# Ranking edges in one pass, plain transfers for blank tiles, a block table spread by TensorE and an earlier release of row loads, in a six-stage graph network kernel

## The chip, the cores and the metric

The kernel runs on one core of a Trainium2 chip. The metric is the device time of one execution in microseconds, as the median of several runs. One program does the whole computation, from the raw edge list to the last normalised node table.

## What is computed

There are 3125 nodes with 16 features, 100000 edges sorted by destination, and 16 attributes per edge. Four layers follow each other; each adds its result to the node table and normalises every row.

```python
edge_index = jnp.stack([src, dst])
x = _layernorm(x + _L0_gnn_ref(x, edge_index, edge_attr_16, ...))   # three edge-conditioned convolutions, mean
x = _layernorm(x + _L1_gnn_ref(x, edge_index, edge_attr_16, ...))   # one more, with a two-layer edge network
x = _layernorm(x + _L2_gnn_ref(x, edge_index))                      # x[col][col] summed by row
x = _layernorm(x + _L3_gnn_ref(x, src, dst))                        # degree-normalised sum
```

An edge-conditioned convolution makes a 16 by 16 matrix from each edge's attributes, multiplies it with the source node's row, and sums the products by destination. That gives six passes over the edges: three in the first layer, one in each of the others. They are called stages 0 to 5 here (`ph` in the code); "the fifth stage" is `ph == 4`, which gathers by destination and sums by source.

## The kernel before

**Ranking (lines 746 to 811).** The 100000 edges lie in 128 lanes of 784. VectorE finds the block of each edge's source node (25 blocks of 125 nodes, lines 763 to 770). For each block it compares (L772, `same`), counts along the lane (the scan of L773), keeps the lane's last count as a column of `hist` (L774), and copies the running count into `pos` where the mask is set (L775). TensorE adds the counts over lanes (lines 1210 and 1211). A second pass over the 25 masks (L791) adds each block's base to `pos`. Lines 793 to 802 then work out which positions of the padded edge list stay empty, 35 columns of them, and lines 805 to 811 turn positions into row numbers of the DRAM table `rec_d`.

**Records (lines 548 to 570, 601 to 632, 815 to 863, 1224 to 1259).** GpSimd first scatters 35 columns of blank rows (L559) and then 782 columns of records of 1232 bytes (L569), each by one indirect DMA. A record holds the edge's attributes in three bf16 parts, its node numbers and its 16 by 16 matrix for stage 3. ScalarE and VectorE split the attributes (`form_chunk`, `records`), TensorE and ScalarE make the matrices, VectorE adds the bias (L860). This goes in chunks of 8 columns through four slots of the buffer `rec`, half a chunk at a time; `rec` shares its memory with `same`. GpSimd waits for both halves' semaphores (`s_rec`, `s_wrec`). The weights are split into three bf16 parts before that (lines 827 to 837), and SP copies the parts into `wstack` (lines 413 to 417).

**Tables (lines 424 to 451, 864 to 942, 1260 to 1267).** When all records are in DRAM, SP reads the node numbers back in sorted order. VectorE makes block numbers, TensorE turns them, VectorE finds the lowest block of each tile of 128 edges (`low`) and the widest span. These 7 columns and one column go to DRAM and come back spread over all partitions (`lowr`, `spans`; lines 437 to 443). From them follow the tables of addresses (`calls`, `last_calls`) and of relative places (`dlt`, `key`, `dplace`). Two turned tables go to DRAM (`place_d`, `dplace_d`) to be read as rows later.

**Stages.** Each stage runs 204 groups of 4 tiles in 51 turns of 4, software-pipelined by hand in `step` functions for each engine. SP's queue issues loads and stores in the order of its program. In the fifth stage SP loads a group's row table into one of four buffers (`load`, L514 to L518), VectorE compares it with the partition numbers (L1062, semaphore `s_oht`) and makes the source masks (L1076), TensorE picks rows (L1335, semaphore `s_tx`) and sums them (L1364), ScalarE copies in between (L718). TensorE's sequencer reads 16 addresses for each pair of groups from `last_calls` (L1437). The wait that the change touches is

```python
sp.wait_ge(s_tx, NG * 4 + g - UN + 1)
sp.dma_start(rrow[:, u, :], dplaces[bass.ds(g, 1), :].to_broadcast([P, GE])).then_inc(s_er[u], 16)
```

Of the kernel before, what the change touches and what calls it, by code (L numbers as in the profile page):

```python
# [52 lines left out]
PADDED = NT * P - E  # L53
PADS = -(-PADDED // P)
RANKED = 832
assert PER + PADS <= RANKED and NC % SLOTS == 2 and 0 < OVER and FULL // CK == NC - 1
# [4 lines left out]
CW = 4 * P + PADS + 8  # L61
# [10 lines left out]
def gnn_kernel(nc, x, src, dst, dst_n, ea, wcat, bias3, rows, wroot, w2, consts, iota_h, out):  # L72
# [4 lines left out]
    with ctx:  # L77
# [10 lines left out]
        rec_d = nc.dram_tensor("rec_d", [NG * GE, RECW // 2], fp32).ap()  # L88
# [4 lines left out]
        low_d = nc.dram_tensor("low_d", [NCH, P], fp32).ap()  # L93
        span_d = nc.dram_tensor("span_d", [1, P], fp32).ap()
# [8 lines left out]
        column = cst[:, 4 * P:4 * P + PADS]  # L103
        diag = cst[:, 4 * P + PADS:4 * P + PADS + 8]
# [20 lines left out]
        tmp_i, tmp2_i = (ints[0:LANES, RANKED * k:RANKED * k + PER + PADS] for k in (2, 3))  # L125
# [12 lines left out]
        pos_all = dplace_x[:, 0:PER + PADS]  # L138
# [7 lines left out]
        pos_i = sb("pos_i", [LANES, PER + PADS + HALF], i32)  # L146
# [111 lines left out]
        s_blank, s_pads = sem("s_blank"), sem("s_pads")  # L258
# [6 lines left out]
        s_turn, s_low, s_lowd = sem("s_turn"), sem("s_low"), sem("s_lowd")  # L265
# [118 lines left out]
        def _(sp):  # L384
# [17 lines left out]
            sp.wait_ge(s_clear, 1)  # L402
            sp.dma_start(X[0:BN, 0:ACC], x.rearrange("(a b) f -> b a f", b=BN)).then_inc(s_x, 16)
            sp.dma_start(X0[0:BN, :], x.rearrange("(a b) f -> b a f", b=BN)).then_inc(s_x, 16)
            sp.dma_start(dstn_i[0:BN, :], dst_n).then_inc(s_x, 16)
# [5 lines left out]
            for a in range(8):  # L411
                sp.dma_start(wrep[F * a:F * a + F, :, :], wroot).then_inc(s_w, 16)
            sp.wait_ge(s_wparts, 1)
# [10 lines left out]
            sp.wait_ge(s_pads, 16 * PADS)  # L424
# [7 lines left out]
            def records(u, i, s):  # L432
# [4 lines left out]
            sp.wait_ge(s_low, 1)  # L437
# [3 lines left out]
            sp.dma_start(lowr[:], low_d.rearrange("c p -> (c p)").unsqueeze(0).to_broadcast([P, NCH * P]))\  # L441
              .then_inc(s_lows, 16)
            sp.dma_start(spans[:], span_d.to_broadcast([P, P])).then_inc(s_lows, 16)

            for k, (turned, d) in enumerate(((turned_b[:], place_d), (turned_i[:], dplace_d))):
# [5 lines left out]
            sp.wait_ge(s_dird, 64)  # L451
# [97 lines left out]
        def _(pool):  # L549
# [47 lines left out]
        def _(act):  # L597
# [31 lines left out]

            act.wait_ge(s_ones, 1)  # L630
# [98 lines left out]
        def _(dve):  # L729
# [18 lines left out]
            V.memset(starts[:], 0)  # L748
            V.memset(sources[:], 0)
            V.memset(homes[:], 0)  # L750
            V.memset(calls[:], 0)
            V.memset(last_calls[:], 0)
            V.memset(zeros[:], 0.0)
            V.memset(X[:], 0.0)
            V.memset(X0[:], 0.0).then_inc(s_clear, 1)
            V.memset(Rr[:], 0.0)
            V.memset(low[:], 0.0)
            V.memset(high[:], 0.0)
            V.memset(pos_i[:, PER + PADS:], 0)
# [17 lines left out]
            dve.wait_ge(s_cst, 32)  # L777
            V.tensor_copy(iota_k[:].rearrange("p (j c) -> p j c", c=P),
# [751 lines left out]
```

## Time and profile before

| | us |
|---|---|
| median of 3 runs | 4209.34 |
| lowest and highest | 4202.73, 4210.49 |
| the profiled execution | 4215.64 |
| its span in the profile | 4213.8 |

| engine | busy, share of the span |
|---|---|
| TensorE (PE) | 66% |
| VectorE (DVE) | 65% |
| ScalarE (ACT) | 43% |
| GpSimd (POOL) | 67% |

The page of the profile gives each engine's busy time, the chain of waits that ended last, and the costliest groups of instructions. The trace behind it can be asked for the same by stretch of time. Times are microseconds from the start of the span. "Issue" is time in which an engine waited for nothing that the profile shows; PEq, SPq and so on are the sequencers of engines, PEld the weight loads of TensorE. Shares of busy time are averages over stages with different limits.

### The profile page before, as it was taken

How to read it: one execution, taken by the hardware profiler on the slowest of the kernel's cores; microseconds unless marked ns; L12 is line 12 of the kernel's file. 1: busy time of each engine (PE TensorE's matmuls, PEld its weight loads, DVE VectorE, ACT ScalarE, POOL GpSimd, SP SyncE). 2: the span in 40 equal slices, each digit the busy share in tenths (PEclk: the TensorE clock that was granted, in tenths of full speed). 3: DMA queues.
4: the chain of work that ended last, by engine and by line, in shares of the span. 5: the costliest groups of instructions: out<-in, count | busy, mean ns of one | idle time of the engine just before them, and what ended most of it. 6: DMA issues, size and time to landing. Idle time of an engine off the chain costs nothing.

```text
span 4213.8 us, 104774 instructions
## 1 busy us (share of the span) xinstructions
PE 2771.6 (66%) x25643; PEld 2119.9 (50%) x25651; DVE 2750.2 (65%) x4634; ACT 1799.0 (43%) x4371; POOL 2838.0 (67%) x2481
## 2 busy tenths in 40 slices
PE   0388888888804777776777767777545452676564
PEld 0266666666603655554555545555333331566343
DVE  9533333333307999997878867887688874888554
ACT  0133343333403766765666656666322221444000
POOL 0477777777714888887999979999799995000000
PEclk9999999999955555555555555555555555555555
DMA  1233333333364777775555545555699993333564
GB/s 30 80 131 131 132 132 131 131 132 131 129 34 132 214 206 205 209 206 155 158 163 157 163 123 163 158 161 160 187 320 322 320 321 89 80 87 86 175 194 138
DMA packets 744796, 671.55 MB, mean 159 GB/s; under 512 B 286862, under 2 KB 639499, under 8 KB 744716
## 3 DMA queue, kind: packets, MB, share of 16 engines
q1 hardware_dynamic: 704716, 541.63, 45.1%
q0 software_dynamic: 40000, 128.96, 8.4%
q8 instruction: 38, 0.62, 0.1%
q14 instruction: 42, 0.34, 0.0%
HBM read 460.39 MB, written 209.72 MB: 159 GB/s over the span
## 4 chain that ended last, share of the span: by engine, by line
POOL 45%; issue 30%; DVE 10%; PE 7%; DMA 4%; SPq 2%; POOLq 1%; ACT 1%; DVEq 0%; ACTq 0%
POOL work L544 28%; POOL rec_d L569 16%; DMA rowbuf<-dplace_d 3%; PE acc L1364 3%; SPq L428 1%; DVE key L773 1%; DVE H L972 1%; DVE work L999 1%; DVE work L1076 1%; DVE early L1062 1%; POOL Rr L593 1%; PE W L1322 1%; POOLq L580 1%; DVE dplace L791 1%; DVE dplace L775 1%
## 5 line engine op out<-in xcount | busy, mean ns | idle before, releaser
L544 POOL TENSOR_TENSOR work<-work,xg 128x512 f32<-128x512 f32 x1632 | 2019.5, 1309 | 309.9 <-ACT work L640 281.9
L972 DVE TENSOR_REDUCE H<-work 128x64 f32<-128x1024 f32 x816 | 999.6, 1225 | 267.1 <-POOL work L544 253.8
L569 POOL DMA_INDIRECT rec_d<-work,pos_i x782 | 751.6, 961 | 238.4 <-issue 238.0
L1364 PE MATMUL acc<-work,ohd 128*128 128x147 bf16 x4080 | 693.8, 325 | 138.4 <-DVE work L1014 122.3
L1308 PE MATMUL TX<-T,early 128*128 x9792 | 490.3, 177 | 435.3 <-ACT xg L681 224.5
L1308 PEld LDWEIGHTS TX<-T,early 128*128 128x128 bf16 x9792 | 407.0, 108 | 602.7 <-ACT xg L681 283.1
L640 ACT ACTIVATE work<-W 128x512 f32<-128x512 f32 x1224 | 666.8, 604 | 37.5 <-PE W L1357 24.1
L1357 PE MATMUL W<-wstack,early 99*128 99x256 bf16 x2448 | 617.2, 407 | 3.0 <-ACT work L640 2.9
L1364 PEld LDWEIGHTS acc<-work,ohd 128*128 128x128 bf16 x4080 | 469.9, 140 | 257.0 <-issue 186.7
L659 ACT ACTIVATE work<-acc 128x384 bf16<-128x384 f32 x408 | 213.7, 524 | 496.9 <-DVE acc L987 496.9
L1247 PE MATMUL acc<-w2s,early 128*128 128x256 f32 x1568 | 382.1, 387 | 10.5 <-DVE work L860 4.1
L1247 PE MATMUL W<-w2s,early 128*128 128x256 f32 x1568 | 372.4, 380 | 0.0
L860 DVE TENSOR_TENSOR work<-acc,b2r 128x512 f32<-128x512 f32 x196 | 135.6, 692 | 322.1 <-PE acc L1247 322.1
L1247 PEld LDWEIGHTS acc<-w2s,early 128*128 128x128 f32 x1568 | 291.5, 191 | 84.1 <-ACT early L628 27.6
L1247 PEld LDWEIGHTS W<-w2s,early 128*128 128x128 f32 x1568 | 298.6, 191 | 49.4 <-ACT early L628 0.3
L1357 PEld LDWEIGHTS W<-wstack,early 99*128 99x128 bf16 x2448 | 261.9, 127 | 80.8 <-ACT xg L681 3.0
L607 ACT ACTIVATE work<-ea_in 128x384 bf16<-128x384 f32 x98 | 51.2, 523 | 566.1 <-DMA rec_d<-work,pos_i 431.9
L987 DVE TENSOR_TENSOR acc<-H,dlt 128x384 f32<-128x384 f32 x408 | 231.1, 566 | 81.1 <-DVE work L1014 78.9
L666 ACT ACTIVATE work<-acc 128x384 bf16<-128x384 f32 x408 | 211.2, 518 | 126.1 <-DVE acc L1008 114.5
L680 ACT ACTIVATE early<-TX 104x512 bf16<-104x512 bf16 x204 | 121.8, 597 | 328.9 <-PE TX L1308 315.0
L818 DVE TENSOR_TENSOR ea_r<-ea_in,work 128x128 f32<-128x128 f32 x98 | 28.6, 292 | 320.8 <-ACT work L607 320.8
L1008 DVE TENSOR_TENSOR acc<-acc,work 128x384 f32<-128x384 f32 x408 | 226.6, 555 | 2.2 <-ACT work L659 1.7
(229 smaller groups left out, 3370.5 us busy)
## 6 DMA issues: line engine op xcount, KB each, us to landing
early<-gathers_d SPq DMA_DIRECT2D x408, 256.0 KB, 2.7
ohd<-ohd_d SPq DMA_DIRECT2D x816, 128.0 KB, 2.5
work<-rec_d SPq DMA_DIRECT2D x204, 512.0 KB, 4.7
gathers_d<-early SPq DMA_DIRECT2D x204, 256.0 KB, 4.0
early<-gathers_d SPq DMA_DIRECT2D x408, 128.0 KB, 2.9
rowbuf<-place_d SPq DMA_DIRECT2D x204, 128.0 KB, 3.9
ohd_d<-ohd SPq DMA_DIRECT2D x204, 128.0 KB, 3.7
rowbuf<-dplace_d SPq DMA_DIRECT2D x204, 128.0 KB, 2.9
```

The costliest lines, as they stand in the source:

```text
L544: return eng.tensor_tensor(w, w, xi, ALU.mult)
L569: pool.indirect_dma_start(rec_d, bass.IndirectOffsetOnAxis(pos_i[0:m, k:k + 1], 0), rec32[0:m, r, k % CK, :], None).then_inc(s_sc[r], 16)
L640: nc.scalar.activation(wr[:, u, 2 * b:2 * b + 2, :].rearrange("p q w -> p (q w)"), W[b][:], ACT.Relu).then_inc(s_wr, 1)
L659: nc.scalar.activation(halves(out)[:, :, 0:F], m3f, ACT.Copy)\
L666: nc.scalar.activation(halves(m3[:, k - 1:k + 1, :, :, :])[:, :, F:2 * F], m3f, ACT.Copy).then_inc(s_mmid, 1)
L972: V.tensor_reduce(msg[:, u, :, :], wr[:, u, :, :].rearrange("p q (o i) -> p q o i", o=F), AX, ALU.add)\
L987: V.tensor_tensor(m3f.rearrange("p (t j) f -> p t j f", j=FAST), m.to_broadcast([P, 2 * GT, FAST, F]), dlt[:, tiles, :].unsqueeze(3).to_br ...
L1008: V.tensor_tensor(m3f, m3f, pair_of(m3, k)[:, :, 0:F], ALU.subtract).then_inc(s_r1, 1)
L1247: last = T.matmul(o, hs[:, at.q % 2, k, P * s:P * s + P], w2s[:, k, :], start=(k == 0), stop=(k == 1))
L1308: last = T.matmul(x_out()[:, F * q:F * q + F], rows, tables[PIECES * q + c], start=(c == 0), stop=(c == PIECES - 1), skip_group_check=True)
L1357: last = T.matmul(W[q // 2][:, HID * (q % 2):HID * (q % 2) + HID], gathers[0:KS, slot(t, u), 1, P * q:P * q + P], wstack[:, HID * ph:HID * ...
L1364: return T.matmul(out, one_hots, x, start=False, stop=False, skip_group_check=True)
```

## The change

Ranking: VectorE makes all 25 masks first. ScalarE sums each mask along the lane into `hist` (an activation with an accumulated output). VectorE meanwhile clears X and X0 and other buffers, splits the weights and makes `wdiag`, all of which stood before or after the ranking. The base of each block is found, and one pass of 25 scans, each starting from the block's base, with a predicated copy each, gives the final positions; within it the first chunk's records are begun in that part of `work` whose masks have been used.

Blank rows: SP fills whole turns at the end of `rec_d`, the rest of one turn, and for each of the 25 blocks its last tile, whose number VectorE works out (`last_i`) and SP loads into registers; a block without edges gets a tile beyond the list. GpSimd waits for all of these (`s_blank`) and then scatters the records. The loads of weights go ahead of those of X on SP's queue.

Tables: VectorE multiplies the identity by each column of `low` and by `span`, and TensorE multiplies by ones, which spreads them over all partitions in PSUM. The order of the table operations is changed, so that `dplace` comes first and `key` and `dlt` last; the store of `dplace_d` goes behind stage 0.

Fifth stage: the load of a row table waits for VectorE's comparison of the buffer's last content instead of TensorE's matmuls with it.

```diff
+FILLED = FULL
+FILLS = 16 * (IT - -(-FILLED // (UN * GT)) + 1 + NB)
...
-        rec_d = nc.dram_tensor("rec_d", [NG * GE, RECW // 2], fp32).ap()
+        rec_d = nc.dram_tensor("rec_d", [(NG + 2 * UN) * GE, RECW // 2], fp32).ap()
...
+            tile_recs = rec_d.rearrange("(i p t) c -> i t p c", p=P, t=UN * GT)
+            whole = -(-FILLED // (UN * GT))
+            sp.wait_ge(s_zero, 3)
+            for i in range(whole, IT):
+                sp.dma_start(turn_recs[i], blank[:].unsqueeze(1).to_broadcast([P, UN * GT, RECW // 2])).then_inc(s_blank, 16)
+            n = whole * UN * GT - FILLED
+            sp.dma_start(tile_recs[whole - 1, UN * GT - n:].rearrange("t p c -> p t c"),
+                         blank[:].unsqueeze(1).to_broadcast([P, n, RECW // 2])).then_inc(s_blank, 16)
             sp.wait_ge(s_wparts, 1)
...
+            sp.wait_ge(s_blank, FILLS - 16 * NB)
+            sp.wait_ge(s_last, 1)
+            for a in range(0, NB, 5):
+                turn, tile = (nc.values_load_multi_w_load_instructions(
+                    last_i[0:1, k, a:a + 5], engines=[mybir.EngineType.SP], min_val=0, max_val=(IT + 1, UN * GT - 1)[k],
+                    skip_runtime_bounds_check_because="tiles are numbered below that")[1] for k in range(2))
+                for k in range(5):
+                    sp.dma_start(tile_recs[bass.ds(turn[k], 1), bass.ds(tile[k], 1), :, :].rearrange("i t p c -> (i t p) c"),
+                                 blank[:]).then_inc(s_blank, 16)
...
-            sp.dma_start(low_d.rearrange("c p -> p c"), low[:], allow_slow_non_contiguous=True).then_inc(s_lowd, 16)
-            sp.dma_start(span_d.rearrange("a p -> p a"), span[:], allow_slow_non_contiguous=True).then_inc(s_lowd, 16)
-            sp.wait_ge(s_lowd, 32)
...
+            keep_places(0, turned_b[:], place_d)
...
-                    sp.wait_ge(s_tx, NG * 4 + g - UN + 1)
+                    sp.wait_ge(s_oht, NG + g - UN + 1)
...
             turns(sp, first_phase, RING)
+            keep_places(1, turned_i[:], dplace_d)
...
-            for j in range(PADS):
-                m = min(P, PADDED - P * j)
-                pool.indirect_dma_start(rec_d, bass.IndirectOffsetOnAxis(pos_i[0:m, PER + j:PER + j + 1], 0),
-                                        blank[0:m, :], None).then_inc(s_pads, 16)
-
+            pool.wait_ge(s_blank, FILLS)
...
                 act.wait_ge(s_ein[r], 16 * (at.turn + 1))
+                if isinstance(at.turn, int) and at.turn == 0 and r > 0:
+                    act.wait_ge(s_ones, 2)
...
+            for a in range(NB):
+                act.wait_ge(s_same, a + 1)
+                if a:
+                    act.wait_ge(s_hist, a)
+                nc.scalar.activation(count[:], same[:, a, :], ACT.Copy, accum_out=hist[:, a:a + 1]).then_inc(s_hist, 1)
...
             for a in range(NB):
-                link(V.tensor_scalar(same[:, a, :], blk[:], float(a), None, ALU.is_equal))
-                link(V.tensor_tensor_scan(count[:], same[:, a, :], same[:, a, :], 0.0, ALU.add, ALU.max))
-                V.tensor_copy(hist[:, a:a + 1], count[:, PER - 1:PER])
-                link(V.copy_predicated(pos[:], same[:, a, :].bitcast(i16), count[:]))
-            V.tensor_copy(grp[:], hist[:]).then_inc(s_hist, 1)
+                V.tensor_scalar(same[:, a, :], blk[:], float(a), None, ALU.is_equal).then_inc(s_same, 1)
+
+            V.memset(X[:], 0.0)
+            V.memset(X0[:], 0.0).then_inc(s_clear, 1)
+            dve.wait_ge(s_w, 13 * 16)
...
-            for a in range(NB):
-                link(V.scalar_tensor_tensor(pos[:], same[:, a, :], base[:, a:a + 1], pos[:], ALU.mult, ALU.add))
...
+            dve.wait_ge(s_same, NB)
+            early_rec = -(-CK * RECW // PER)
+            for a in range(NB):
+                link(V.tensor_tensor_scan(count[:], same[:, a, :], same[:, a, :], base[:, a:a + 1], ALU.add, ALU.max))
+                link(V.copy_predicated(pos[:], same[:, a, :].bitcast(i16), count[:]))
+                if a == early_rec:
+                    V.memset(rec[:, 0, :, KO:KO + 4], 1.0).then_inc(s_ones, 1)
+                if a == early_rec + 1:
+                    records(Batch(0, 0))
...
+            for c in range(NCH):
+                V.tensor_scalar(lowr[:, P * c:P * c + P], ident, low[:, c:c + 1], None, ALU.mult)
+            V.tensor_scalar(spans[:], ident, span[:, 0:1], None, ALU.mult).then_inc(s_low, 1)
...
+            dve.wait_ge(s_lows, 1)
+            link(V.tensor_reduce(far[:], TX[:, 0:P], AX, ALU.max))
...
-            link(V.tensor_tensor(key[:], dblk[:], lowr[:, 0:NT], ALU.subtract))
-            link(V.scalar_tensor_tensor(key[:], key[:], float(KEY), splace[:], ALU.mult, ALU.add))
...
+            dve.wait_ge(s_rel, 1)
+            link(V.scalar_tensor_tensor(rel[:, 0:NT], lowr[:, 0:NT], -float(P), tab[:, 0, :], ALU.mult, ALU.add))
+            link(V.tensor_tensor(dblk[:], dblk[:], lowr[:, 0:NT], ALU.subtract))
+            link(V.scalar_tensor_tensor(key[:], dblk[:], float(KEY), splace[:], ALU.mult, ALU.add))
...
+            pe.wait_ge(s_low, 1)
+            T.matmul(W[0][:], ones[:], lowr[:, 0:BANK], start=True, stop=True)
+            T.matmul(W[1][:, 0:NCH * P - BANK], ones[:], lowr[:, BANK:], start=True, stop=True)
+            T.matmul(TX[:, 0:P], ones[:], spans[:], start=True, stop=True).then_inc(s_lows, 1)
             pe.wait_ge(s_rel, 1)
```

## Rows read from the trace of the kernel before

**Rows 1.** The page's chain that ended last: shares of the span by line.
```profile
POOL work L544 28%; POOL rec_d L569 16%; DMA rowbuf<-dplace_d 3%; PE acc L1364 3%; SPq L428 1%; DVE key L773 1%; DVE H L972 1%; DVE work L999 1%; DVE work L1076 1%; DVE early L1062 1%; POOL Rr L593 1%; PE W L1322 1%; POOLq L580 1%; DVE dplace L791 1%; DVE dplace L775 1%
```

**Rows 2.** Busy time by stretch: node loads, record scatter, tables, fifth stage.
```profile
core 0: us, PE busy (x) PEld busy (x) DVE busy (x) ACT busy (x) POOL busy (x), PEclk, DMA share, GB/s
10.00:18.00 8.00, 0.00 (x0) 0.00 (x0) 7.69 (x11) 0.00 (x0) 0.00 (x0) 1.00 0.48 44
190.00:1181.00 991.00, 847.31 (x4192) 661.20 (x4192) 312.31 (x666) 378.01 (x760) 752.00 (x783) 0.98 0.36 131
1257.00:1313.00 56.00, 10.45 (x66) 7.94 (x67) 29.17 (x52) 1.75 (x5) 0.00 (x0) 0.53 0.19 37
3590.00:3900.00 310.00, 215.18 (x3268) 194.12 (x3266) 254.91 (x1019) 145.01 (x408) 0.00 (x0) 0.54 0.34 88
```

**Rows 3.** Timeline of POOL: start, length, what, idle before and its releaser.
```profile
143.97 1.15 POOL L559 DMA_INDIRECT rec_d<-blank,pos_i  x1 [142.67 <-DVE pos_i L811]
...
190.66 0.97 POOL L569 DMA_INDIRECT rec_d<-work,pos_i  x1 [0.30 <-issue]
```

**Rows 4.** Timeline of DVE in the table stage.
```profile
1268.41 0.16 DVE L894 TENSOR_REDUCE span<-high 128x1 f32<-128x7 f32 x1
...
1282.56 0.28 DVE L900 TENSOR_REDUCE far<-spans 128x1 f32<-128x128 f32 x1 [12.87 <-DMA spans<-span_d]
...
1308.95 0.35 DVE L953 TENSOR_SCALAR early<-rowbuf,cst 128x512 bf16<-128x512 bf16 x1 [6.47 <-DMA rowbuf<-place_d]
```

**Rows 5.** DMA issues of the first 30 us: count, size, us to landing.
```profile
ints<-in_dst SPq DMA_DIRECT2D x1, 392.0 KB, 3.7
```

**Rows 6.** Timeline of DVE from 0 to 160 us.
```profile
10.00 0.57 DVE L765 TENSOR_SCALAR ints<-ints 128x784 int32<-128x784 int32 x1
...
15.03 0.57 DVE L772 TENSOR_SCALAR work<-blk 128x784 bf16<-128x784 f32 x1
15.64 1.79 DVE L773 TENSOR_TENSOR_SCAN key<-work 128x784 f32<-128x784 bf16 x1
...
17.53 1.02 DVE L775 COPY_PREDICATED dplace<-work,key 128x784 f32<-128x784 int16 x1
...
107.25 26.74 DVE L791 SCALAR_TENSOR_TENSOR dplace<-work,base,dplace 128x784 f32<-128x784 bf16 x25
...
138.47 0.58 DVE L805 CAST pos_i<-dplace 128x819 int32<-128x819 f32 x1
...
144.72 0.88 DVE L829 CAST early<-early 16x1024 bf16<-16x1024 f32 x1
...
153.59 0.42 DVE L843 CAST T<-X 128x512 bf16<-128x512 f32 x1
...
155.84 0.29 DVE L818 TENSOR_TENSOR ea_r<-ea_in,work 128x128 f32<-128x128 f32 x1
```

**Rows 7.** Groups of 3590 to 3900: count, busy us, mean ns, idle before.
```profile
L1076 DVE TENSOR_SCALAR work<-iota_k,key 128x384 bf16<-128x384 int16 x816 | 204.6, 314 | 10.1 <-PE acc L1364 7.0
```

**Rows 8.** Timeline of ACT, PE and DVE around the first half chunk.
```profile
143.19 0.52 ACT L607 ACTIVATE work<-ea_in 128x384 bf16<-128x384 f32 x1 [134.26 <-DVE work L813]
...
161.51 0.60 ACT L621 ACTIVATE early<-TX 99x512 bf16<-99x512 bf16 x1 [4.94 <-PE TX L1229]
...
164.55 3.78 PE L1247 MATMUL W<-w2s,early 128*128 128x256 f32 x8
...
168.55 2.02 PE L1247 MATMUL W<-w2s,early 128*128 128x256 f32 x8
...
170.61 0.69 DVE L860 TENSOR_TENSOR work<-W,b2r 128x512 f32<-128x512 f32 x1 [1.54 <-PE W L1247]
```

**Rows 9.** Line 1437 from 3695 to 3719: ns min, median, max; first, last start.
```profile
L1437 PEldq TENSOR_LOAD <-last_calls x8: 1102/1104/1112, 3696.1 to 3717.4; - x8
```

**Rows 10.** The chain of waits from 3700 to 3712: start, length, what.
```profile
3707.76 0.35 DVE early L1062
...
3709.74 0.42 PE TX L1335 x2
```

More of the change, by code:

```diff
@@ L102, in gnn_kernel @@
         iota = cst[:, 3 * P:4 * P]
-        column = cst[:, 4 * P:4 * P + PADS]
-        diag = cst[:, 4 * P + PADS:4 * P + PADS + 8]
+        column = cst[:, 4 * P:4 * P + PLACES]
+        diag = cst[:, 4 * P + PLACES:4 * P + PLACES + 8]
         identb = sb("identb", [P, P], bf16)
@@ L145, in gnn_kernel @@
         free = sb("free", [LANES, NB], fp32)
-        pos_i = sb("pos_i", [LANES, PER + PADS + HALF], i32)
+        pos_i = sb("pos_i", [LANES, PER], i32)
+        last_f = sb("last_f", [1, NB], fp32)
+        last_i = sb("last_i", [1, 2, NB], i32)
         ea_in = sb("ea_in", [LANES, SLOTS, CK, F], fp32)
@@ L422, in _ @@
                 ea_load(c, c % SLOTS, c - SLOTS + 1)
-            sp.wait_ge(s_pads, 16 * PADS)
+            sp.wait_ge(s_blank, FILLS)
             for r in range(SLOTS):
@@ L747, in _ @@
             V.memset(ones[:], 1.0)
[L748 to L759, printed above, removed]
             link(V.memset(dplace_x[:], 0.0))
@@ L771, in _ @@
             for a in range(NB):
-                link(V.tensor_scalar(same[:, a, :], blk[:], float(a), None, ALU.is_equal))
-                link(V.tensor_tensor_scan(count[:], same[:, a, :], same[:, a, :], 0.0, ALU.add, ALU.max))
-                V.tensor_copy(hist[:, a:a + 1], count[:, PER - 1:PER])
-                link(V.copy_predicated(pos[:], same[:, a, :].bitcast(i16), count[:]))
-            V.tensor_copy(grp[:], hist[:]).then_inc(s_hist, 1)
+                V.tensor_scalar(same[:, a, :], blk[:], float(a), None, ALU.is_equal).then_inc(s_same, 1)
+            V.memset(X[:], 0.0)
+            V.memset(X0[:], 0.0).then_inc(s_clear, 1)
+            dve.wait_ge(s_w, 13 * 16)
+            for v, p in ((wc, wpart), (bw, bpart)):
+                link(V.tensor_copy(p[:, 0, :], v[:]))
+                link(V.tensor_tensor(v[:], v[:], p[:, 0, :], ALU.subtract))
+                link(V.tensor_copy(p[:, 1, :], v[:]))
+                link(V.tensor_tensor(p[:, 2, :], v[:], p[:, 1, :], ALU.subtract))
             dve.wait_ge(s_cst, 32)
+            for k in range(4):
+                last = V.tensor_tensor(wdiag[:, k, :, :], wrep[:, k, :].unsqueeze(1).to_broadcast([P, 8, F]),
+                                       diag.unsqueeze(2).to_broadcast([P, 8, F]), ALU.mult)
+            last.then_inc(s_wparts, 1)
             V.tensor_copy(iota_k[:].rearrange("p (j c) -> p j c", c=P),
                           iota_i[:, 0:FAST * KEY].rearrange("p (j c) -> p j c", c=KEY)[:, :, 0:P])
+            for v in (starts, sources, homes, calls, last_calls):
+                V.memset(v[:], 0)
+            for v in (zeros, Rr, low, high):
+                V.memset(v[:], 0.0)
             dve.wait_ge(s_pre, 1)
@@ L914, in _ @@
             link(V.tensor_tensor(h, h, bits_i[:], ALU.add))
-            link(V.tensor_scalar(dblk[:], dblk[:], near[:, 0:1], None, ALU.mult))
-            link(V.scalar_tensor_tensor(dplace[:], dblk[:], -float(P), tab[:, 0, :], ALU.mult, ALU.add))
-            link(V.tensor_tensor(key[:], dblk[:], lowr[:, 0:NT], ALU.subtract))
-            link(V.scalar_tensor_tensor(key[:], key[:], float(KEY), splace[:], ALU.mult, ALU.add))
-            link(V.tensor_copy(iota_p, iota))
-            V.tensor_copy(span[:], far[:]).then_inc(s_rel, 1)
-            dve.wait_ge(s_rel, 1)
-            dve.wait_ge(s_wstack, 16 * (len(WSTACK) + PIECES))
-            V.memset(gathers[:, :, 1, :], 0.0)
-            link(V.tensor_tensor(dblk[:], dblk[:], lowr[:, 0:NT], ALU.subtract))
-            for j in range(FAST):
-                V.tensor_scalar(dlt[:, :, j], dblk[:], float(j), None, ALU.is_equal)
             V.tensor_copy(calls[:, :, :, 2 * GT:],
@@ L942, in _ @@
             last.then_inc(s_dir, 1)
+            dve.wait_ge(s_rel, 1)
+            link(V.scalar_tensor_tensor(rel[:, 0:NT], lowr[:, 0:NT], -float(P), tab[:, 0, :], ALU.mult, ALU.add))
+            link(V.tensor_tensor(dblk[:], dblk[:], lowr[:, 0:NT], ALU.subtract))
+            link(V.scalar_tensor_tensor(key[:], dblk[:], float(KEY), splace[:], ALU.mult, ALU.add))
+            for j in range(FAST):
+                last = V.tensor_scalar(dlt[:, :, j], dblk[:], float(j), None, ALU.is_equal)
+            link(last)
             def turn_places(t, u):
```

101 lines of the change are left out of this document (40 added, 61 removed).

## The prediction, made before the changed kernel was run

> **What bounds the kernel now.** I read the chain of waits first, for its lines [rows 1], then busy time by stage [rows 2], then the engines' own timelines in the three places that the diff touches. GpSimd (POOL) owns most of the time: its products (L544) and its record scatter (L569) are 44% of the chain. The products are not touched. The scatter runs 990 us at a fixed pace: one instruction of 0.97 us and 0.30 us to issue [rows 3], 782 times, 1.267 us each, and POOL waits for nothing else there. So the scatter cannot be made shorter by this change; it can only begin earlier. It now begins at 190.66 [rows 3]. Three waits are open to the change: 0 to 190.66, in which VectorE (DVE) ranks the edges and POOL then scatters 35 blank rows' worth; the table stage 1257 to 1313, where DVE is busy 29 of 56 us [rows 2] and idles 12.87 and 6.47 us for DMAs [rows 4]; and the fifth stage, 3590 to 3900.
>
> A change of 0.2% is 8.4 us here; less than that a measurement does not tell from none.
>
> **Part 1, the way to the first record scatter.** Before: ranking ends and POOL starts its 35 blank scatters at 143.97, which end at 190.66; these 46.7 us hide the splitting of the weights and the first chunk's matrices. After, POOL has no blanks, so that hidden work must come earlier or lies bare. I rebuild the time line.
>
> The edge tables land about 5.0 us in: SP issues the second at some 1.3, and it takes 3.7 [rows 5]. Twelve memsets no longer stand ahead. Six operations follow (10.00 to 15.03 [rows 6]): 10.0. Then 25 comparisons of 0.57 in a row, with no wait between them. Linked they took 0.60 each, 15.0. In the fifth stage 816 unlinked ones of 0.314 are busy 204.6 us and not 256.2 [rows 7], so each starts 0.06 before the other's end; I take 0.51, 12.8, which gives 22.8. The Trainium skill, page "VectorE: DVE Perf Modes", section "The DRAIN you can't avoid", says the next operation does not start before the pipe is empty and that leaving out semaphores gains nothing; by that the sum would be 14.3 and everything below 1.5 us later. The row speaks against it.
>
> Then the filler that was elsewhere: the moved memsets (all that stood ahead of 10.00, less a start of 0.9 and the 0.8 of dplace, so about 8.2), weight splits and diagonals (144.72 to 153.59, 8.9 [rows 6]), one copy of 0.3: 17.4, at 40.2. Beside it ScalarE (ACT) sums the 25 masks. No row has an accumulating ACT pass of 784 columns; the nearest is 0.60 for 512 [rows 8]. Scaled by length that is 0.92, and 25 make 23.0, from 10.6 to 33.6, and TensorE's two small products about 1.2 more: under the filler, so free. Lower bound of its cost: nothing, for DVE has the filler anyway. Upper bound: twice the row, 1.84 each, 46 us, to 57.8, 17.6 us bare. I take the row and 0.
>
> Some 14 operations on 25 columns, 0.2 each, make 3.1 (this includes the six new ones for the blank tiles' numbers): 43.3. Now the one pass: scan from 15.64 to just before 17.53 and predicated copy 1.02 [rows 6]; with the one-column copy (0.07) and the comparison gone 2.88 a block, 72.0 for 25. The scan now begins from a column of SBUF instead of 0.0; no row shows that, and I give it nothing (0.1 us more each would be 2.5). The early chunk inside the loop costs 1.2. At 116.5. What is removed: 26.74 of second pass (L791) and the 4.5 of blank places up to 138.47 [rows 6]. The tail, from 138.47 to ACT's first chunk at 143.19 [rows 6, 8], is 4.7: rows written and ACT released at 121.2, against 143.2. This is the visible part, 22 us.
>
> From there POOL waits for the first half chunk's matrices. ACT may form chunk 1 only after the second memset, and everything of ACT behind it (the transposed copies) waits too; DVE first splits the node table (153.59 to 155.84, 2.3 [rows 6]). With ACT's two copies this is some 3.0: 124.2. From ACT's transposed copy to the end of the second addition took 161.51 to 171.30 [rows 8], 9.8: POOL starts at 134.0. Before, the same work was done at 171.3 and POOL was still busy with blanks. Gain 190.66 - 134.0 = 56.7, of which I take 56.
>
> The blank tiles themselves are SP's. Three fills of 2048, 2048 and 384 rows and 25 tiles of 128 rows of 1232 bytes are 9.5 MB. SP issues them behind the weights and the moved node loads (which need s_clear, about 23, and then some 10 us of issuing): from about 35. The scatter moves 131 GB/s at a DMA share of 0.36 [rows 2], so full engines give about 360 GB/s, 26 us. The ten register loads cost at most 1.1 each [rows 9], the 25 issues about 0.5. All landed by about 90 to 100. Behind these waits on SP stand the loads of edge attributes for chunk 4 and later, wanted from about 146, and the nine pieces of the weight stack, wanted at 124. So free, with 35 us of cover; beyond that each us costs one.
>
> **Part 2, the table stage.** Before, from L894 (1268.41) DVE needs to 1308.95 to the first one-hot [rows 4]. The trip through DRAM is the first idle, 12.87. In its place come 8 short multiplications by the identity (1.4) and three products of 1024 columns in all; at the lower pace 1024 fp32 columns cost 3.8 (eight passes of 256 columns, 3.78 [rows 8]), at the higher 2.0. The copies of turned_b and the memset and copy that move into this place (2.5) cover all but 0.2. So 12.9 - 1.6 = 11.3. The second idle, 6.47, was the store of dplace and the first group's loads; the loads now start after the first store only, some 15 us ahead of need, and what is left is the register load and branch, about 1.0: 5.5. One operation of key (1.0) and a copy go. Sum 17.5. Bounds: 13 if the products run slow and late, 19.3 if both idles go whole. The store of dplace moves behind the first stage's last stores on SP: two DMAs and a landing, about 3 us, covered by the node update, which keeps TensorE off the next stage's loads for over 10 us; without that cover 3 us.
>
> **Part 3, the fifth stage.** The chain of waits there runs through the load of each row table, and one would take off all of it. It is not what sets the pace. Counted from the stage's first, group 80's comparison is at 3707.76 to 3708.11 and its matmuls start at 3709.74 [rows 10], 1.6 us after their table was ready. What TensorE waits for is its own sequencer: one load of 16 registers per pair takes 1.104, and the eight shown are 3.04 apart [rows 9], which is 310 us over 102 pairs [rows 2]; the rest of each 3.04 is address arithmetic and issue. The earlier load makes the table wait longer. Gain 0 to 5 for the first groups; I take 1.
>
> **Sum.** 56 + 17.5 + 1 = 74.5. Against the profiled execution, 4215.6, this gives 4141; that execution is 6.3 us above the median of the three runs, and from the median 4209.3 it gives 4135.
>
> **Rivals.** *The row loads do set the pace* in the fifth stage. For it: the chain names them. Then DVE is next, busy 254.9 of 310 [rows 2], and 55 us more go: 4080. Against it: the 1.6 us by which the table is early [rows 10]. Chance 0.07.
>
> *TensorE stays at its lower clock for the first chunks.* Eight passes took 3.78 after the idle time and 2.02 next [rows 8]; over the whole scatter the granted clock is 0.98, the 2.4 GHz level [rows 2]. Before, POOL had 30 us of blanks while the first chunks were made; now it wants a half chunk each 5.07 us from the first one on, and at the lower clock one takes about 8. Some 20 us of that cost 4 halves of 3, less what is ready: about 8 to 12, 4145. The Trainium skill, page "TensorE: Matmul & The Clock Gate", Part 1, has the low clock as the default, which activity lifts, at a time that differs from run to run; by that this can differ between runs. Chance 0.07.
>
> *Blank tiles come late*, the case that is slower. POOL's whole scatter now stands behind one wait on all 28 transfers. If their rows moved no faster than the 64-byte rows of the node loads, 44 GB/s [rows 2], 9.5 MB would take 215 us and POOL would start near 250, 116 late: 4250. It decides from a landing at about 208 us on, which is 46 GB/s. Against it: rows of the same 1232 bytes move at 131 GB/s at a third of the share. Chance 0.04.
>
> *The ranking is not shorter*, because ACT's sums take twice the row: 17 us given back, 4152, within the range; chance 0.05.
>
> **Numbers.** Forecast 0.74, the rivals as above, 0.03 for what I do not see. Range: gain up to 56 + 19 + 5 and 10 for the spread of runs, 4120; down to 56 - 17.6 + 13 = 51, 4158. Left out are the fast rival, the slow one and the unseen, 0.14. Faster by over 0.2%: 0.95; slower: 0.04.
>
> **What would show it.** First record scatter at 134 and not 191, the scatter's length unchanged near 990; scan and predicated copy 25 times and no L791; all blanks landed before 100. First one-hot about 40 - 17 = 23 us after the reduction of span. The fifth stage as long as before, within 5 us, its register loads still 3.0 apart. Wrong if POOL's first record scatter waits on s_blank, if ACT's sums run past 45 us, or if the fifth stage falls under 300.

## The result, and the profile after

The changed kernel takes 4140.65 us (median of 4 runs, 4135.46 to 4141.97) against 4206.03 (4 runs, 4202.36 to 4210.49). The ratio is 0.9842, with a 95% interval of 0.9825 to 0.9859: 59 to 74 us faster. The profiled execution took 4135.46 us, with a span of 4133.4; the profiled one of before had a span of 4213.8. Between these two executions the gain is 80.4, and it is taken apart below; between the medians it is 65.4. Nearly all of the difference is the spread of runs: the profiled execution of before lies 9.6 above its median, and that of after, the lowest of its four, 5.2 below.

The page's chain of the changed kernel, shares of the span by line, answers to [rows 1]:

```profile
POOL work L558 29%; POOL rec_d L579 16%; PE acc L1376 4%; DVE work L1084 2%; SPq L446 1%; DVE key L830 1%; PE TX L1347 1%; DVE H L980 1%; DVE early L1070 1%; DVE work L1007 1%; POOL Rr L603 1%; PE W L1334 1%; DVE dplace L831 1%; POOLq L590 1%; PE H L1347 1%
```

The row loads (`rowbuf<-dplace_d`, 3% before) have left the chain. TensorE's sums (L1376) and VectorE's masks (L1084) of the same stage stand in their place, and the stage is as long as before (380.0 us against 380.7, below). A line that leaves the chain is not yet time gained.

GpSimd's timeline, as in [rows 3], and what it waited for up to 1200 us (total, times, longest):

```profile
134.75 1.15 POOL L579 DMA_INDIRECT rec_d<-work,pos_i  x1 [133.46 <-DVE work L867]
136.21 0.96 POOL L579 DMA_INDIRECT rec_d<-work,pos_i  x1 [0.31 <-issue]
...
POOL rec_d L579 <- issue: 237.7, 780, 0.3
```

The first record scatter starts at 134.75 and not at 190.66; the matrices of the first half chunk (L867) release it, not the blanks. The pace is the old one, 1.27 us.

The way there, from the timeline of all engines:

```profile
10.38 12.02 DVE L777 TENSOR_SCALAR work<-blk 128x784 bf16<-128x784 f32 x25
10.98 0.86 ACT L646 ACTIVATE key<-work 128x784 f32<-128x784 bf16 x1 [2.29 <-DVE work L777]
11.74 0.19 ACT L646 ACTIVATION_READ_ACCUMULATOR key<-work 128x1 f32 x1
...
36.73 0.19 ACT L646 ACTIVATION_READ_ACCUMULATOR key<-work 128x1 f32 x1
37.06 0.59 PE L1218 MATMUL W<-hist,cst 128*128 128x25 f32 x2 [37.06 <-ACT key L646]
39.25 0.16 DVE L801 COPY total<-W 128x25 f32<-128x25 f32 x1
...
42.07 1.85 DVE L830 TENSOR_TENSOR_SCAN key<-work,base 128x784 f32<-128x784 bf16 x1
...
120.25 0.98 DVE L843 TENSOR_TENSOR pos_i<-ints 128x784 int32<-128x784 int32 x1
121.43 0.52 ACT L619 ACTIVATE work<-ea_in 128x384 bf16<-128x384 f32 x1 [52.05 <-DVE work L844]
124.09 0.58 ACT L633 ACTIVATE early<-TX 99x512 bf16<-99x512 bf16 x1
127.11 3.78 PE L1255 MATMUL W<-w2s,early 128*128 128x256 f32 x8
131.11 1.94 PE L1255 MATMUL W<-w2s,early 128*128 128x256 f32 x8
133.08 0.69 DVE L867 TENSOR_TENSOR work<-W,b2r 128x512 f32<-128x512 f32 x1 [1.46 <-PE W L1255]
```

And the blank tiles: SP's 25 issues, and the wait of GpSimd's sequencer for all blanks (duration in ns, then its start):

```profile
56.28 24.02 SPq L434 DMA_DIRECT2D rec_d<-blank  x25
```

```profile
L575 POOLq EVENT_SEMAPHORE  x1: 12038/12038/12038, 69.7 to 69.7; - x1
```

That wait ends at 69.7 + 12.0 = 81.7, which is when the last blank has landed.

VectorE in the table stage, to be read beside [rows 4]:

```profile
1199.74 0.58 DVE L872 CAST ints<-tabs 128x816 int32<-128x816 f32 x1 [89.75 <-DMA tabs<-rec_d]
...
1210.19 0.16 DVE L901 TENSOR_REDUCE span<-high 128x1 f32<-128x7 f32 x1
...
1215.53 0.29 DVE L913 TENSOR_REDUCE far<-TX 128x1 f32<-128x128 f32 x1
...
1233.43 1.14 DVE L961 TENSOR_SCALAR early<-rowbuf,cst 128x512 bf16<-128x512 bf16 x4 [1.04 <-issue]
```

From the reduction of `span` (L901) to the first one-hot (the comparison of L961, which makes masks of zeros and ones and begins stage 0): 23.2 us, before 40.5. Both long idles are gone.

The ends of stages, from the timelines of VectorE and TensorE. Kernel before (the tables' arrival; TensorE's closing product of stage 0; VectorE reading the sums of the fourth stage and the counts of the fifth):

```profile
1257.96 0.59 DVE L865 CAST ints<-tabs 128x816 int32<-128x816 f32 x1 [90.85 <-DMA tabs<-rec_d]
1941.82 1.06 PE L1278 MATMUL acc<-zeros 128*128 128x512 bf16 x2 [3.49 <-issue]
3521.37 0.77 DVE L1124 COPY Yw<-acc 128x384 f32<-128x384 f32 x2 [6.86 <-PE acc L1278]
3902.10 0.18 DVE L1132 TENSOR_SCALAR cnt<-acc 128x25 f32<-128x25 f32 x1 [8.23 <-PE acc L1278]
```

The changed kernel, the same three places:

```profile
1864.35 1.04 PE L1290 MATMUL acc<-zeros 128*128 128x512 bf16 x2 [8.12 <-issue]
3442.05 0.77 DVE L1132 COPY Yw<-acc 128x384 f32<-128x384 f32 x2 [6.68 <-PE acc L1290]
3822.04 0.18 DVE L1140 TENSOR_SCALAR cnt<-acc 128x25 f32<-128x25 f32 x1 [8.74 <-PE acc L1290]
```

| stretch | before | after | gain |
|---|---|---|---|
| to the first record scatter | 190.66 | 134.75 | 55.91 |
| from there to the tables' arrival | 1067.30 | 1064.99 | 2.31 |
| to the first one-hot | 50.99 | 33.69 | 17.30 |
| to the closing product of stage 0 | 632.87 | 630.92 | 1.95 |
| to the sums of the fourth stage | 1579.55 | 1577.70 | 1.85 |
| the fifth stage, to its counts | 380.73 | 379.99 | 0.74 |
| the rest of the span | 311.70 | 311.36 | 0.34 |

One thing in these rows was not foreseen: behind its last sum of stage 0 TensorE waits 8.12 us, for which the trace names no releaser; before it was 3.49. Taken by itself, this gives 4.6 us back.

The fifth stage in the changed kernel: busy time of its groups (columns as in [rows 2]), the longest wait of VectorE there, and TensorE's register loads (count: duration in ns, least, median, most):

```profile
3510.00:3820.00 310.00, 214.08 (x3268) 192.97 (x3268) 249.54 (x1021) 144.83 (x408) 0.00 (x0) 0.55 0.37 88
```

```profile
DVE work L1084 <- PE acc L1376: 53.7, 96, 1.2
```

```profile
L1449 PEldq TENSOR_LOAD <-last_calls x20: 1102/1106/1120, 3600.8 to 3658.1; - x20
```

And VectorE's longest wait in the same stage of the kernel before, from 3590 to 3900:

```profile
DVE early L1062 <- DMA rowbuf<-dplace_d: 36.7, 88, 1.3
```

VectorE used to wait 36.7 us for its row tables; now it waits 53.7 us for TensorE's sums to free a buffer.

### The profile page after: what moved, and what is told of

The parts are those of the page before. It is cut to its first block, busy times and chain, and to the rows that moved or that the text cites. A ratio compares the mean times of both kernels' runs of the same rounds, so it can differ in the third digit from the quotient of the medians.

```text
span 4133.4 us, 104869 instructions
## 1 busy us (share of the span) xinstructions
PE 2772.6 (67%) x25649; PEld 2120.1 (51%) x25657; DVE 2706.2 (65%) x4587; ACT 1821.7 (44%) x4421; POOL 2799.2 (68%) x2446
## 4 chain that ended last, share of the span: by engine, by line
POOL 46%; issue 31%; DVE 10%; PE 8%; SPq 1%; POOLq 1%; DMA 1%; ACT 1%; DVEq 1%; ACTq 0%
POOL work L558 29%; POOL rec_d L579 16%; PE acc L1376 4%; DVE work L1084 2%; SPq L446 1%; DVE key L830 1%; PE TX L1347 1%; DVE H L980 1%; DVE early L1070 1%; DVE work L1007 1%; POOL Rr L603 1%; PE W L1334 1%; DVE dplace L831 1%; POOLq L590 1%; PE H L1347 1%
## 5 line engine op out<-in xcount | busy, mean ns | idle before, releaser
L1376 PE MATMUL acc<-work,ohd 128*128 128x147 bf16 x4080 | 693.8, 325 | 138.0 <-DVE work L1022 121.3
L657 ACT ACTIVATE work<-W 128x512 f32<-128x512 f32 x1224 | 666.7, 603 | 37.5 <-PE W L1369 24.2
L1376 PEld LDWEIGHTS acc<-work,ohd 128*128 128x128 bf16 x4080 | 469.5, 140 | 256.6 <-issue 186.2
L867 DVE TENSOR_TENSOR work<-acc,b2r 128x512 f32<-128x512 f32 x196 | 135.6, 692 | 319.8 <-PE acc L1255 319.8
L1084 DVE TENSOR_SCALAR work<-iota_k,key 128x384 bf16<-128x384 int16 x816 | 204.9, 314 | 53.8 <-PE acc L1376 53.7
```

What stands on the lines that cost most here:

```text
L657: nc.scalar.activation(wr[:, u, 2 * b:2 * b + 2, :].rearrange("p q w -> p (q w)"), W[b][:], ACT.Relu).then_inc(s_wr, 1)
L1084: last = V.tensor_scalar(oh4[:, u, q, 0:w * P], iota_k[:, 0:w * P], key[:, bass.ds(m * GT + q, 1)], None, ALU.is_equal)
L1376: return T.matmul(out, one_hots, x, start=False, stop=False, skip_group_check=True)
```

## Experiments

All are edits of the changed kernel. Times are medians, ratios go against the kernel before on the same chip.

**The old wait in the fifth stage, alone.**

```diff
-                    sp.wait_ge(s_oht, NG + g - UN + 1)
+                    sp.wait_ge(s_tx, NG * 4 + g - UN + 1)
```

> Only the wait of the row loads in the fifth stage is put back. The fifth stage is measured from VectorE's first copy of the fourth stage's sums to its read of the fifth stage's counts: 380.7 us in the kernel before, 380.0 in the changed one. Theory (TensorE's sequencer sets the pace, the early load only lets tables wait longer): 380 to 382, the time as that of the changed kernel within 2 us. Rival (the row loads set the pace, as the chain of the kernel before had it): 20 to 55 us more, about 4160 to 4195.

4139.1 us, ratio 0.9823 (0.9806 to 0.9839). VectorE's two reads at the ends of the fourth and fifth stage:

```profile
3446.61 0.77 DVE L1132 COPY Yw<-acc 128x384 f32<-128x384 f32 x2 [6.65 <-PE acc L1290]
3827.45 0.18 DVE L1140 TENSOR_SCALAR cnt<-acc 128x25 f32<-128x25 f32 x1 [8.91 <-PE acc L1290]
```

The stage takes 380.84, 0.85 more. `DMA rowbuf<-dplace_d 3%` is back in its chain, and worth less than 1 us. Single executions do not tell even that from nothing: in five versions below that leave this stage alone, with the early load, it takes 379.7 to 380.7 (383.0 and 383.4 in two more, whose TensorE program is moved by 115 instructions). The rival is out.

**Constant addresses in the fifth stage**, so that TensorE's sequencer neither loads registers nor works out addresses; then the same with the old wait.

```diff
-                    if u % 2 == 0:
-                        regs[0] = nc.values_load_multi_w_load_instructions(
-                            last_calls[0:1, bass.ds(t.i, 1), u // 2, :]
...
+                    regs[0] = [2 * PIECES * F * (q % 4) for q in range(2 * GT)] + [3 * SLOT * (q % 4) for q in range(2 * GT)]
```

> TensorE's addresses in the fifth stage are constants: no load of 16 registers per pair of groups and no address arithmetic, while every matmul, comparison and load stays (the sums go to wrong places, since the block numbers are left out). Theory (sequencer sets the pace): a pair comes down from 3.04 us towards VectorE's 2.45 (250 us busy over 102 pairs), the stage from 380 to 320 to 340, the time to 4080 to 4100. Rival 1 (row loads set the pace): 380, no change. Rival 2 (the loop VectorE's masks, TensorE's sums, masks sets it, and the sequencer is only the 0.25 to 0.7 us of issue in the chain): some 350 to 360.

> Constant addresses as in the run before it, and the old wait of the row loads as well (block numbers of the fifth stage left out again). It tells what the earlier load is worth once the sequencer is out of the way. Theory: the buffer of four tables still has more than a load's 3.1 us of lead, so the stage is as in the run with constant addresses alone, within 5 us. Rival (the loads are next in line): the stage is 15 us or more longer than with constant addresses alone.

4071.82 us (0.9668, 0.9652 to 0.9684) and 4073.15 (0.9668, 0.9651 to 0.9685). With constant addresses alone, the two reads and the busy time of the stage:

```profile
3446.60 0.77 DVE L1132 COPY Yw<-acc 128x384 f32<-128x384 f32 x2 [6.57 <-PE acc L1290]
3761.27 0.18 DVE L1140 TENSOR_SCALAR cnt<-acc 128x25 f32<-128x25 f32 x1 [5.96 <-PE acc L1290]
```

```profile
3510.00:3755.00 245.00, 150.17 (x3244) 127.28 (x3245) 242.52 (x1023) 144.45 (x407) 0.07 (x1) 0.98 0.41 107
```

The stage takes 314.67, 65.3 less, and VectorE is busy 242.5 of 245 us: it is the next bound. More went than the theory had. The granted clock rose too, from 0.55 to 0.98, from mostly 1.2 GHz to nearly always 2.4, and TensorE's busy time fell from 214 to 150 us; how much of the 65.3 came by way of the clock is not parted. With the old wait as well:

```profile
3443.06 0.77 DVE L1132 COPY Yw<-acc 128x384 f32<-128x384 f32 x2 [6.56 <-PE acc L1290]
3759.88 0.18 DVE L1140 TENSOR_SCALAR cnt<-acc 128x25 f32<-128x25 f32 x1 [6.43 <-PE acc L1290]
```

316.82, 2.2 more. Even with the sequencer out of the way the earlier load is worth 2 us.

**Which part of the sequencer's work?** First the load kept and its values unused (the line of constants above, behind the load); then one load of 32 registers for two pairs.

> Fifth stage: TensorE still loads 16 registers for each pair, but its addresses are constants, as in the run with constant addresses (block numbers of the fifth stage left out). It parts the 65 us which that run took off. Theory (the load of 1.1 us is the main part): the stage stays at 345 us or more, its loads 2.8 to 3.0 us apart. Rival (the address arithmetic, spread between the products, is the main part): 330 or less.

> Fifth stage: TensorE loads 32 addresses once for two pairs of groups instead of 16 for each pair. A load of 16 takes 1.104 us in the trace. Theory (the sequencer sets the pace, and constant addresses took 65 us off): what one load of 32 takes less than two of 16 comes off, 51 times: between 0 (2.2 us) and 28 us (1.65, if half of a load is fixed cost), the stage 352 to 380. Rival (TensorE's queue runs dry during the longer load, so that the uncovered part of it is as long as that of two): 380 or more.

With the values unused the time was 4068.97 us (0.9665, 0.9651 to 0.968) and the stage 314.8, but no register load is in its trace: it left out what it was to keep and only repeats the run above. What load and arithmetic are worth stays unparted. Their sizes are in the trace of the changed kernel: from 3600 to 3660 the 20 register loads shown above take 22 us of TensorE's sequencer, and the address operations (L1284; the run with constant addresses has none) some 10 us.

```profile
L1284 PEldq FUSED_REGOPS  x160: 42/62/79, 3600.0 to 3660.0; - x160
```

One load of 32 gave 4135.37 us (0.9823, 0.9807 to 0.984); its loads, and the busy time of the stage:

```profile
L1449 PEldq TENSOR_LOAD <-last_calls x10: 2127/2130/2132, 3603.3 to 3657.1; - x10
```

```profile
3509.00:3819.00 310.00, 196.33 (x3268) 176.91 (x3268) 245.24 (x1020) 144.53 (x408) 0.00 (x0) 0.70 0.34 89
```

A load of 32 takes 2.130, two of 16 take 2.212: going from 16 to 32 saves next to nothing, and the stage (380.2) gains nothing. That is where the theory's range ends and the rival's begins, so this run does not tell them apart. The clock rose here too, to 0.70, and TensorE was busy 196 us instead of 214 without a shorter stage. So the clock alone does not set the pace.

**Blank turns written five more times**, each time behind a wait for the last.

```diff
...
+            for i in [i for _ in range(AGAIN) for i in range(whole, IT)]:
+                if i == whole:
+                    again += 1
+                    sp.wait_ge(s_blank, FILLS - 16 * (IT - whole) * (AGAIN + 1 - again))
+                sp.dma_start(turn_recs[i], blank[:].unsqueeze(1).to_broadcast([P, UN * GT, RECW // 2])).then_inc(s_blank, 16)
```

> SP writes the two whole blank turns five more times behind the 25 blank tiles, each time after the last has landed, and GpSimd waits for all. In the changed kernel the last blank lands at 81.8 us and the first record scatter starts at 134.8. Five times 5 MB at about 330 GB/s and 2 us of landing are some 85 us: landed at about 167. Theory (52 us of cover, then each us costs one): the first scatter starts at 168, about 33 us later, time about 4173. Rival 1 (blanks cost from the first us): 85 us later. Rival 2 (GpSimd is held by something else, or the record scatters overtake): no change.

4183.5 us, ratio 0.9935 (0.9919 to 0.9952). GpSimd's sequencer waits for the blanks, and its first scatter:

```profile
L582 POOLq EVENT_SEMAPHORE  x1: 108676/108676/108676, 69.5 to 69.5; - x1
```

```profile
179.17 1.15 POOL L586 DMA_INDIRECT rec_d<-work,pos_i  x1 [177.88 <-issue]
```

The last blank lands at 69.5 + 108.7 = 178.2, 96.5 us later (19.3 a round, not 17), and the scatter starts 44.4 later. The difference, 52.1, is the cover. The time is 44 above that of the first experiment, on the same chip. Theory confirmed; the rate was mis-sized.

**Each mask summed twice by ScalarE.**

> ScalarE sums each of the 25 masks twice, the second result being the one used. In the changed kernel the sums run from 10.98 to 36.92, 1.04 us each, VectorE's filler ends at 39.25, so 2.3 us less TensorE's 1.1 are spare. Theory: sums end at 63, VectorE takes the totals at 64 instead of 39.25, everything behind moves by 25 us: first record scatter at 159, time about 4165. Rival (sums hidden beside other work whatever they take): no change. Rival (the blank tiles or the matrices set the start): less than 10 us.

4157.75 us, ratio 0.9878 (0.9862 to 0.9895). VectorE's read of the totals, and the first scatter:

```profile
62.35 0.18 DVE L803 COPY total<-W 128x25 f32<-128x25 f32 x1 [23.30 <-PE W L1221]
...
157.74 1.15 POOL L579 DMA_INDIRECT rec_d<-work,pos_i  x1 [156.44 <-DVE work L869]
```

ScalarE's last sum ends at 61.15, 24.2 later, the totals come 23.1 later, the scatter 23.0. The 1.1 between is the room that the sums had before the filler ended; past it every microsecond of them costs one. Expected were 25.

**The spread through DRAM again**, with the new order and the late store kept.

```diff
-            pe.wait_ge(s_low, 1)
-            T.matmul(W[0][:], ones[:], lowr[:, 0:BANK], start=True, stop=True)
...
+            sp.dma_start(low_d.rearrange("c p -> p c"), low[:], allow_slow_non_contiguous=True).then_inc(s_lowd, 16)
...
```

> The lowest blocks and the span go to DRAM and back again to be spread, as in the kernel before; the new order of the table operations and the late store of dplace stay. From the reduction of span to the first one-hot was 40.5 us before and 23.2 after. Prediction's split: 11.3 of the 17.5 us come from the spread, so 34.5 here; by the trace of the changed kernel (14.1 from span to far by DRAM, 5.3 by TensorE, one scaling operation less) 8 to 9, so 31 to 32. Rival (the order and the late store carry the whole gain): 23 to 25. Time 8 to 11 us more than the changed kernel.

4137.04 us, ratio 0.9828 (0.9812 to 0.9844): not slower. VectorE in the table stage, and TensorE at the end of stage 0:

```profile
1209.64 0.16 DVE L910 TENSOR_REDUCE span<-high 128x1 f32<-128x7 f32 x1
1223.50 0.28 DVE L919 TENSOR_REDUCE far<-spans 128x1 f32<-128x128 f32 x1 [10.25 <-DMA spans<-span_d]
1240.81 1.14 DVE L966 TENSOR_SCALAR early<-rowbuf,cst 128x512 bf16<-128x512 bf16 x4 [1.05 <-issue]
...
1863.32 1.06 PE L1291 MATMUL acc<-zeros 128*128 128x512 bf16 x2 [3.11 <-issue]
```

Span to one-hot is 31.2, 7.9 us more, as the second number of the expectation had it. But stage 0 ends no later: TensorE's wait behind the last sum is 3.11 again, 5.0 less. The other 3 or so lie within what stage 0 varies: from first one-hot to closing product it took 631 to 637 us in the changed kernel and in the first experiment, whose programs are the same up to there.

**TensorE's program moved.** The wait of 8.12 us came with the three spreading products, which put 12 instructions more into TensorE's program. 58 or 29 one-column products early on move the rest of the program by 115 or 57 instructions.

```diff
+            for _ in range(58):
+                T.matmul(TX[:, 0:1], identb[:], identb[:, 0:1], start=True, stop=True)
```

> The changed kernel with 58 one-column products on TensorE while it idles near 55 us; nothing else. They move TensorE's program behind them by 115 instructions, so that with the 12 of the three spreading products stage 0 ends 127 instructions behind its place in the kernel before. After its last sum of stage 0 TensorE waited 3.5 us in the kernel before, 3.1 with the spread through DRAM, and 6.5 to 8.1 in every kernel with the three products. Theory (where the code lies decides that wait): back to 3 to 4, time 4 us less. Rival (the three products or what follows them cause it): 6.5 to 8.1 again, no change of the time.

> The changed kernel with 29 one-column products in the same place, 57 instructions. Theory (the code's place decides): the wait at the end of stage 0 may be anywhere from 3 to 8, and differs from that with 58 if the place matters in steps finer than that. Rival (the products cause it): 6.5 to 8.1 as with 0 and with 58.

4137.13 us (0.982, 0.9807 to 0.9834) with 58, 4134.43 (0.9821, 0.9806 to 0.9836) with 29. The closing product of stage 0, with 58 and then with 29:

```profile
1869.59 1.06 PE L1292 MATMUL acc<-zeros 128*128 128x512 bf16 x2 [3.69 <-issue]
```

```profile
1863.40 1.06 PE L1292 MATMUL acc<-zeros 128*128 128x512 bf16 x2 [3.15 <-issue]
```

The wait is short again with the three products in place, so they do not cause it; where the program lies does. The nine kernels here whose TensorE program is the changed kernel's up to this point waited 6.5 to 8.1, the kernel before and the four others (one of them below) 3.1 to 3.7. The trace shows what fills the difference. In the changed kernel, TensorE's weight loads behind the branch that ends stage 0 (L1465, 3.31 us), and the instruction queue in its list of DMA queues (packets, MB, share) from 1858.95 to 1864.3:

```profile
1858.94 0.10 PEld L1290 LDWEIGHTS acc<-zeros 128*128 128x128 bf16 x1 [3.01 <-issue]
1864.35 0.13 PEld L1290 LDWEIGHTS acc<-zeros 128*128 128x128 bf16 x2 [5.30 <-issue]
```

```profile
q8 instruction: 1, 0.02, 1.2%
```

The first weight load follows the branch at once, the second 5.4 us later, and between them one transfer of 16 KB runs on a queue for instructions. So it is in all nine: the second load comes 2.2 to 2.5 us after that transfer begins. In the five others the second load follows the first within 0.02 us, and no such transfer lies between. That TensorE waits for its next instructions is argued from this order; no run tried it.

Both moves give the short wait, so how fine the steps are stays open. A gain in time was not shown: with 58 the fifth stage took 383.0 instead of 380.0 and stage 0 was long (636.8), and the ratios overlap with that of the first experiment.

**The first chunk's matrices before the ranking ends.** ScalarE and TensorE idle from 70 to 121 us, yet chunk 0's matrices were made only behind the forming of chunk 1. Here both halves of chunk 0 are finished first, VectorE adds the first bias just before it writes the rows, and the split of the node table (2.2 us) moves behind the scatter.

```diff
             form_chunk(Batch(0, 0))
+            for q in range(2):
+                transposed(Batch(0, q))
+                relus(Batch(0, q))
...
+            bias_added(Batch(0, 0))
             turn_edges = UN * GT * P
...
-            parts(X)
```

> Both half chunks of chunk 0 get their matrices while VectorE still ranks (TensorE and ScalarE are idle from 70 to 121 us there), the bias of the first half is added before the last six ranking operations, that of the second right behind them, and the split of the node table moves behind the scatter's work. Theory (GpSimd's start is set by the first half chunk's matrices, 12.5 us behind the rows, not by blanks): first record scatter at 123.5 instead of 134.8, time 10 to 11 us less, about 4129. Rival 1 (chunk 1 is then late): GpSimd stalls after 8 columns and half or more of it is given back. Rival 2 (blanks set the start): no change.

> The kernel with chunk 0's matrices early, and the same 58 one-column products. First record scatter at 123 as there; if the code's place decides the wait at the end of stage 0 (6.7 us there), it falls to 3 to 4 and the time to about 4122; if not, about 4126.

4125.58 us, ratio 0.98 (0.9783 to 0.9816); with the 58 products as well 4128.89 (0.9804, 0.9791 to 0.9818). GpSimd without them:

```profile
123.10 1.15 POOL L583 DMA_INDIRECT rec_d<-work,pos_i  x1 [121.81 <-DVE work L844]
...
134.96 0.96 POOL L583 DMA_INDIRECT rec_d<-work,pos_i  x1 [1.74 <-DVE work L844]
```

The first scatter starts 11.7 us earlier, right behind the rows, and the ninth waits 1.7 for chunk 1. This version is faster than both kernels; on the same chip two versions above with the old start took 4135.4 and 4137.0. It also shows what bounded the start: the matrices.

With the 58 products the wait at the end of stage 0 fell from 6.70 to 3.11, as the theory of the code's place has it, but the time did not fall to 4122: the fifth stage took 383.4 instead of 380.3, as it took 383.0 with the same 58 above. So the place of the program seems to give in one stage and to take in another; why it takes in the fifth was not looked into.

## Why the prediction was right

Forecast 4135, measured 4140.65, faster as foreseen.

**Part 1: 56 forecast, 55.9 measured**, with errors that cancel. The comparisons took 12.02 instead of 12.8, 0.48 each. The Trainium skill, "VectorE: DVE Perf Modes", "The DRAIN you can't avoid", says that chaining operations without semaphores does not avoid the wait for an empty pipe; by that they would have taken 14.3. The same section adds: "A next op that is not held starts earlier". With that the trace agrees: each comparison takes 0.56, and the next begins 0.48 after it began. The prediction took only the first half of the section, and its doubt from [rows 7] was right. It also counts six operations before the comparisons where there are seven, but uses their whole time. ScalarE's sums were mis-sized: 0.92 each from the length alone, but an accumulating pass is 0.86 and then 0.19 to read the accumulator, 1.04 from one to the next. They ended at 36.9 and not at 33.6. With TensorE's two products that left 1.2 us before the filler ended at 39.25; the doubled sums show that the next microsecond would have cost one. The scan from a column was given nothing and costs 0.06 each (1.85 against 1.79 before), 1.5 in all. The filler, 16.9, and the small operations, 2.8, were shorter than 17.4 and 3.1. ACT was released at 121.4, forecast 121.2. The matrices released GpSimd, as said, 0.7 late. The blanks landed at 82 and had 52 us of cover, not 35.

**Part 2: 17.5 forecast, 17.3 measured; its split was wrong.** I gave the spread by TensorE 11.3. It is worth 7.9 to the first one-hot: the trip through DRAM takes 13.9 us from span to far, the way over TensorE 5.3, and one scaling operation more costs 0.6. The step that failed counted the moved memset and copy as cover for the products only; they fill the DMA's idle time just as well. So the order and the later store carry 9.4, not 6.2. (The terms written there, 11.3, 5.5, 1.0 and a copy, add up to about 18, not 17.5.) And I looked no further than the first one-hot: the same products moved TensorE's program, and stage 0 ended with 4.6 us more of waiting (3.0 to 4.6 in the nine kernels that have it).

**Part 3: 1 forecast, 0.7 measured, 0.85 when undone**, both no more than the stage varies. The chain named the row loads, and the lead of 1.6 us in [rows 10] was the better witness. Without the sequencer's addresses 65 us go: that they held the stage at its pace is shown, directly or by the clock. That the register load is the main part of it is not.

**The rivals.** Row loads as the pace: excluded. TensorE at its lower clock: eight passes took 3.78 and the next eight 1.94, as in [rows 8], and 780 scatters wait for nothing but issue. Blanks late: they begin to cost 52 us later than they landed, as the blanks written again show; that was not near. (The 46 GB/s at which this rival was to decide spreads 9.5 MB over all 208 us; from SP's start at 35 it would be 55.) Sums twice as long: 23 us when forced, 17 forecast.

**Sum.** The parts that the change makes are 55.9 + 17.3 + 0.7 - 4.6 = 69.3, inside the 59 to 74 of the ratio. The 80.4 between the profiled executions has 11.1 us besides: 6.6 in stage 0, which differed by that much between two kernels whose programs are the same up to its end, and 4.5 in the scatter, the reading back and the later stages. What made them shorter is not shown; the two profiled executions lie 14.8 us further apart than the medians, which is more. Of the 74.5 forecast for the three parts 73.9 were measured. That the sum came so near is luck in part 1, where errors of opposite sign met, and in part 2, whose split was wrong; and the wait that nobody forecast is missing from it.

## What to carry over

A line's share in the chain says where the last wait ended, not what its removal would give: look how long the loaded data then lies unused, and what the engine behind it does meanwhile. When work is moved to another engine to be free there, price that engine's whole instruction (here with the read of its accumulator) and state the cover in microseconds. Before counting a gain at the start of a stage, look whether its end comes earlier too.

## What the runs showed of the hardware

Loading registers from SBUF on TensorE's sequencer took 1.106 us for 16 and 2.130 for 32, so that making batches of 32 saved next to nothing; a load of one register (L1279 of the changed kernel) took 0.493. The end of stage 0, where TensorE branches over the other variant's code, cost 3.1 to 3.7 or 6.5 to 8.1 us, depending on where the program lies; in the long case a transfer of 16 KB on an instruction queue falls between its first two weight loads. That it causes the wait was not tried. Removing sequencer work between TensorE's products raised its granted clock from 0.55 to 0.98 in the same stage.
